# Experts on tokens sorted by expert, in a decoder layer of two attentions and a mixture of eight experts

## The diff under test

- The routing of each block yields a one-hot row per token (`oh`), from which matmuls with a triangle and with ones count each token's rank within its expert. POOL scatters the token's row (128 values, its score, its number) with an indirect DMA into `bkt`, a table in DRAM with room for 1,024 rows of each expert. SyncE fills that table with empty rows (4.3 MB) during the first attention.
- When all are scattered, 15 tiles of 128 rows are computed: the first 128 rows of each expert, and 7 tiles for what goes beyond them. Which tiles these are is worked out on the chip (`past_m`, `full`, `sel`), their rows are gathered by an indirect DMA and go once through DRAM (`gen`), and their weights are addressed by registers. Each tile is stored with an indirect DMA to its tokens' rows.
- The hidden layer, the second layer and the third layer norm leave `phase_bc`. The exponential of the gates goes from POOL to ACT, the scaling to `x2` too; the routing is a single matmul with `w_red` and `wg` multiplied beforehand.
- `turnover` is replaced by written-out orders for each engine: the last block's projections (`phase_a(ITEMS + 2)`) now stand within step 2 of `phase_bc`, not behind step 3. On SyncE's queue the value loads of a step stand ahead of the last Q and K store, and `vtm` is loaded in the step after.

```diff
 # TensorE, phase_bc
-                if live(h):
-                    for k in range(2):
-                        need(pe, "gl_done", h, k + 1, 2)
-                        for n in range(2):
-                            mm = pe.matmul(ps[:, 4 + n, :], gl[:, k, :], w2[:, k, n * 4:(n + 1) * 4, :], ...)
-                    for e in range(E):
-                        mm = pe.transpose(ps[:, 2 + e // 4, (e % 4) * P:(e % 4 + 1) * P], xm[:, e, :], ident[:, :])
-                        for e in range(E):
-                            pe.matmul(hid, w1[:, e, k * P:(k + 1) * P], xmT[:, e, :], start=(e == 0), stop=False)
+                if live(q6):
+                    need(pe, "oh_done", q6)
+                    need(pe, "pos_done", q6 - 1)
+                    counts(q6)
+                    pe.matmul(ps[:, 7, P:P + E], tri[:, :], oh[:, q6, :], start=False, stop=True).then_inc(sem("rank_done"), 1)
...
-            turnover(phase_a, phase_bc)
+            phase_a(ITEMS + 1, 1, between=lambda: phase_bc(1, 1))
+            phase_bc(2, 0, between=lambda: phase_a(ITEMS + 2, 0))
+            phase_bc(3, 1)
...
+            for t in range(TILES + 2):
+                if t + 1 < TILES:
+                    x_tr(t + 1)
+                if t < TILES:
+                    hidden(t)
+                if t > E and t - 1 < TILES:
+                    g_tr(t - 1)
+                if 0 < t <= E:
+                    second(t - 1)
+                if t < OVER:
+                    wreg.append(pe.value_load(wcol[0:1, t:t + 1], min_val=0, max_val=(E - 1) * 512))
+                if t - 2 >= E:
+                    second(t - 2)
 # GpSimd
+            def scatter(r):
+                need(pool, "x2_done", r)
+                need(pool, "score_done", r)
+                need(pool, "pos_done", r)
+                pool.indirect_dma_start(bkt, bass.IndirectOffsetOnAxis(pos[:, r:r + 1], 0), x2[:, r, :], None, ...).then_inc(sem("bkt_in"), 16)
...
+            for k, (lo, hi) in enumerate(SETS):
+                for t in range(lo, hi):
+                    if t == hi - 1 and k + 1 < len(SETS):
+                        set_rstd(k + 1)
+                    tile_store(t)
 # SyncE
+            for s in range(4, ITEMS):
+                phase_a(s, s % 2)
+                fill(2 * (s - 4))
+                fill(2 * (s - 4) + 1)
...
-            phase_b(3, 1)
-            phase_a(ITEMS + 2, 0)
-            phase_b(4, 0)
-            phase_a(ITEMS + 3, 1)
+            load_qk(3, 1)
+            phase_a(ITEMS + 2, 0)
+            phase_b(3, 1)
+            load_qk(4, 0)
+            phase_b(4, 0)
+            load_qk(5, 1)
+            phase_a(ITEMS + 3, 1)
...
+            sp.wait_ge(sem("bkt_in"), 16 * ITEMS)
+            for t in range(0, E, 2):
+                sp.dma_start(xt[:, t, :], bkt[bass.ds(t * CAP, P), :]).then_inc(sem(f"xt_in{t}"), 16)
 # VectorE, a tile
+            def tile_sum(t):
+                dve.wait_ge(sem("o_done"), t + 1)
+                dve.scalar_tensor_tensor(out=y3[:, t, :], in0=ps[:, 4 + t % 2, 0:C], scalar=xt[:, t, C:C + 1], in1=xt[:, t, 0:C],
+                                         op0=ALU.mult, op1=ALU.add).then_inc(sem("y3_done"), 1)
+                dve.bn_stats(...); dve.bn_aggr(...); dve.tensor_scalar(...)
```

More of the change, by code:

```diff
@@ L24 @@
 G = 16
+OVER = ITEMS - 1
+TILES = E + OVER
+SLOTS = E * OVER
+ROW = C + 2
+CAP = ITEMS * P
+FAR = 1000000
+RUN = 8
+RUNS = OVER * P // RUN
+S_TILE, S_RUNS, S_TRI, S_EXP = 4, 4 + OVER, 4 + OVER + RUNS, 4 + OVER + RUNS + SLOTS
+SLOT_W = S_EXP + 3 * E
 EPS = 1e-5
@@ L38 @@
 WARM_UP = 10
+FILLERS = 8
+SETS = ((0, 2), (2, 5), (5, 8), (8, 11), (11, 13), (13, 15))
+SET_OF = [k for k, (lo, hi) in enumerate(SETS) for _ in range(lo, hi)]
 R_SPLIT = ((0, 1), (1, 4), (4, 8))
@@ L73, in const_tables @@
     prio = np.tile(np.arange(E, 0, -1, dtype=np.float32), (P, 1))
-    return {"c_left": left, "c_right": right.reshape(R0, H * SEQ), "c_prio": prio}
+    e_of, m_of = np.repeat(np.arange(E), OVER), np.tile(np.arange(1, OVER + 1), E)
+    slot = np.zeros((SLOTS, SLOT_W), np.float32)
+    slot[:, 0] = CAP * e_of + P * m_of
+    slot[:, 1] = slot[:, 0] / RUN
+    slot[:, 2] = 1.0
+    slot[:, 3] = (F + C + C) * e_of
+    slot[:, S_TILE:S_RUNS] = np.arange(1, OVER + 1)
+    slot[:, S_RUNS:S_TRI] = np.repeat(np.arange(1, OVER + 1), P // RUN)
+    slot[:, S_TRI:S_EXP] = np.arange(SLOTS)[:, None] <= np.arange(SLOTS)[None, :]
+    slot[:, S_EXP:] = e_of[:, None] == np.tile(np.arange(E), 3)[None, :]
+    tri = (np.arange(P)[:, None] < np.arange(P)[None, :]).astype(np.float32)
+    base = np.tile(np.arange(E, dtype=np.float32) * (CAP // P), (P, 1))
+    fill = np.zeros((P, ROW), np.float32)
+    fill[:, C + 1] = np.full(P, FAR, np.int32).view(np.float32)
+    ids = (np.arange(ITEMS)[None, :] * P + np.arange(P)[:, None]).astype(np.int32)
+    run = (np.arange(P, dtype=np.float32) % (P // RUN) + FAR)[:, None]
+    part = np.zeros((3 * E, E + 3), np.float32)
+    part[np.arange(3 * E), np.tile(np.arange(E), 3)] = 1.0
+    part[np.arange(3 * E), E + np.repeat(np.arange(3), E)] = 1.0
+    return {"c_slot": slot, "c_route": np.concatenate([prio, base, run, tri], axis=1), "c_part": part, "c_fill": fill, "c_ids": ids,
+            "c_left": left, "c_right": right.reshape(R0, H * SEQ)}
 def build(nc, a, out):
@@ L118, in build @@
         ob = sb("ob", [P, C])
[L119 to L133, removed]
+        wg_in = sb("wg_in_sb", [G, C + E])
+        wg_sq = sb("wg_sq", [G, E])
+        ones16 = sb("ones16", [G, P])
+        wg_m = sb("wg_m", [C, E])
+        wg_r = sb("wg_r", [C, E])
+        wR = sb("wR", [C, E])
+        w12 = sb("w12", [P, E * (F + 2 * C)])
+        b1T = sb("b1T", [P, E, 2])
+        bf = sb("bf", [3 * E, F + C])
+        pick = sb("pick", [3 * E, E + 3])
+        bfa = sb("bfa", [3 * E, F + C], BF16)
+        bfb = sb("bfb", [3 * E, F + C], BF16)
+        bfc = sb("bfc", [3 * E, F + C], BF16)
+        bfr = sb("bfr", [3 * E, F + C])
+        bfs = sb("bfs", [3 * E, F + C], BF16)
+        exp_s = sb("exp_s", [3 * E, E], BF16)
+        exp_g = sb("exp_g", [3 * E, OVER], BF16)
+        route = sb("route", [P, 2 * E + 1 + P])
+        slot = sb("slot", [SLOTS, SLOT_W])
+        gen = nc.dram_tensor("gen", [OVER * P, ROW], FP32, kind="Internal").ap()
         nhalf = sb("nhalf", [P, 1])
@@ L238, in steps @@
                 body(s, s % 2)
[L240 to L247, removed]
         def rows(t):
@@ L447, in phase_b @@
                         pool.tensor_tensor(pB[:, heads, :], sB[:, heads, :], over(mB[:, heads], SEQ), ALU.subtract).then_inc(sem("pB_done"), 1)
[L448 to L454, removed]
+                if between:
+                    between()
+                if live(q):
+                    scatter(q)
                 if live(b):
@@ L638, in _, with counts, phase_bc @@
             steps(2, ITEMS + 1, phase_a)
-            pe.wait_ge(sem("zeroed"), 5)
-            def phase_bc(s, par):
+            pe.wait_ge(sem("zeroed"), 4)
+            def counts(t):
+                pe.matmul(ps[:, 7, P:P + E], onesb[:, :], baseb[:, :], start=True, stop=False)
+                for g in range(t):
+                    pe.matmul(ps[:, 7, P:P + E], onesb[:, :], oh[:, g, :], start=False, stop=False)
+            def phase_bc(s, par, between=None):
                 b, c, d = s - 1, s - 2, s - 4
-                f, g, h = s - 4, s - 5, s - 6
+                r, q6 = s - 5, s - 6
                 if s == 1:
@@ L682, in phase_bc @@
                             mm.then_inc(sem("PTB_done"), 1)
+                if between:
+                    between()
+                if live(r):
+                    need(pe, "x2_done", r)
+                    need(pe, "x2T_ev", r - 1)
+                    pe.transpose(ps[:, 1, 0:P], x2[:, r, 0:C], ident[:, :]).then_inc(sem("x2T_tr"), 1)
                 if live(d):
@@ L755, in _ @@
-            turnover(phase_a, phase_bc)
-            pe.wait_ge(sem("ffn_in"), 16 * 6)
+                if live(r):
+                    need(pe, "x2T_ev", r)
+                    need(pe, "oh_done", r - 1)
+                    need(pe, "pos_done", r - 1)
+                    if r == 0:
+                        pe.wait_ge(sem("wR_done"), 1)
+                    pe.matmul(ps[:, 7, 0:E], x2T[:, :], wR[:, :], start=True, stop=True).then_inc(sem("logit_done"), 1)
+            phase_a(ITEMS + 1, 1, between=lambda: phase_bc(1, 1))
@@ L760, in _, with keep_busy @@
+            pe.matmul(ps[:, 7, E:2 * E], ones16[:, :], wg_sq[:, :], start=True, stop=True).then_inc(sem("wR_mm"), 1)
             for s in range(4, ITEMS + 6):
                 phase_bc(s, s % 2)
+            def keep_busy(n):
+                for k in range(n):
+                    pe.matmul(ps[:, 3, :], bl[:, :], br[:, 0, 0:512], start=True, stop=True)
+            pe.wait_ge(sem("place"), 2 * ITEMS)
+            counts(ITEMS - 1)
+            pe.matmul(ps[:, 7, P:P + E], onesb[:, :], oh[:, ITEMS - 1, :], start=False, stop=True).then_inc(sem("count_done"), 1)
```

(206 more changed lines are left out.)

542 lines of the change are left out of this document (261 added, 281 removed).

## The program it belongs to

```python
x = layernorm(x + attn(x))            # 16 heads, causal, alibi; x is (16, 64, 128)
x = layernorm(x + xattn(x, ctx, side))  # 16 heads of 8; softmax(QK + side) * side
# experts: 8, hidden 256, each token uses one
x_red = x @ w_red
wg_n = wg / maximum(norm(wg, axis=1), 0.0001)
gates = softmax(x_red @ wg_n.T)
scores, idx = max(gates), argmax(gates)
h = gelu((x @ W1[e] + b1[e]) at e = idx, approximate=False)
o = (h @ W2[e] + b2[e]) at e = idx
x = layernorm(x + o * scores)
```

## Where the time went without the edit

| | |
|---|---|
| median of 3 runs | 290.13 us (288.68 to 290.17) |
| the profiled execution | 288.39 us |
| its span | 286.6 us |
| PE (TensorE) busy | 258.5 us, 90% |
| DVE (VectorE) busy | 190.6 us, 67% |
| ACT (ScalarE) busy | 121.2 us, 42% |
| POOL (GpSimd) busy | 93.3 us, 33% |
| mean granted clock of TensorE | 0.949 |
| DMA | 68670 packets, 16.31 MB |

### Profiler output for the unedited kernel

One profiled execution on the slowest core, in us unless ns is written; L12 is line 12 of the kernel. 1 busy time (PEld: TensorE's weight loads), 2 busy tenths in 40 slices (PEclk: granted clock), 3 DMA queues, 4 the chain that ended last, 5 costly groups with the idle time before them and its releaser, 6 DMA issues.

```text
span 286.6 us, 5284 instructions
## 1 busy us (share of the span) xinstructions
PE 258.5 (90%) x1905; PEld 185.7 (65%) x1905; DVE 190.6 (67%) x523; ACT 121.2 (42%) x248; POOL 93.3 (33%) x103
## 2 busy tenths in 40 slices
PE   7899898999999999998835889999999998989990
PEld 4677373838384847557734877878697767667660
DVE  1568475758585848557684693987789665857725
ACT  2120514353536353586664646654744423212210
POOL 7002403030303030336660773736546222331200
PEclk9599999999999999999795679999988999999998
DMA  4942204101101016606423596006021001000000
GB/s 152 325 146 64 105 1 155 45 24 47 52 17 57 11 57 91 95 9 122 68 23 90 70 121 80 15 0 81 13 21 19 14 14 21 10 10 2 9 9 9
DMA packets 68670, 16.31 MB, mean 57 GB/s; under 512 B 61171, under 2 KB 66783, under 8 KB 68389
## 3 DMA queue, kind: packets, MB, share of 16 engines
q1 hardware_dynamic: 67748, 14.85, 25.3%
q10 hardware_dynamic: 896, 1.14, 1.1%
HBM read 11.16 MB, written 4.82 MB: 56 GB/s over the span
## 4 chain that ended last, share of the span: by engine, by line
PE 52%; issue 18%; DVE 11%; POOL 7%; ACT 6%; DMA 3%; SPq 2%; POOLq 0%; ACTq 0%; DVEq 0%
PE ps L736 10%; PE ps L706 7%; PE ps L518 6%; PE ps L559 5%; PE ps L573 4%; POOL nA L429 3%; PE ps L697 3%; PE ps L529 3%; PE ps L549 3%; POOL nB L460 2%; DVE sA L957 2%; PE ps L738 2%; PE ps L660 2%; DMA qk<-qk_scr 2%; ACT spare L858 1%
## 5 line engine op out<-in xcount | busy, mean ns | idle before, releaser
L429 POOL TENSOR_TENSOR nA<-eA,iA 128x1024 f32<-128x1024 f32 x8 | 15.5, 1934 | 81.5 <-DVE iA L960 73.6
L736 PE MATMUL ps<-spare,w 128*128 128x128 f32 x256 | 32.6, 281 | 1.9 <-ACT spare L858 1.7
L736 PEld LDWEIGHTS ps<-spare,w 128*128 128x128 f32 x256 | 29.8, 191 | 5.1 <-issue 4.7
L529 PE MATMUL ps<-mT,xTa 128*64 128x512 f32 x128 | 29.2, 597 | 2.2 <-DVE zs L953 2.2
L789 ACT ACTIVATE Zs<-ps 128x512 f32<-128x512 f32 x32 | 18.8, 596 | 26.5 <-PE ps L529 26.5
L421 POOL TENSOR_TENSOR rs<-ve,nhalf 128x1 f32<-128x1 f32 x24 | 13.5, 562 | 49.0 <-DVE ve L939 49.0
L706 PE MATMUL ps<-w,gl 128*128 128x512 f32 x64 | 29.0, 596 | 0.0
L518 PE MATMUL ps<-xTa,gT 128*128 128x128 f32 x224 | 26.4, 276 | 0.0
L518 PEld LDWEIGHTS ps<-xTa,gT 128*128 128x128 f32 x224 | 25.6, 192 | 1.0 <-issue 1.0
L447 POOL TENSOR_TENSOR pA<-sB,mB 128x512 f32<-128x512 f32 x16 | 16.7, 1044 | 18.4 <-DVE mB L1039 18.4
L460 POOL TENSOR_TENSOR nB<-eA,mk 128x512 f32<-128x512 f32 x16 | 20.3, 1290 | 4.6 <-ACT eA L851 4.4
(11 more groups left out here) (156 smaller groups left out, 477.5 us busy)
## 6 DMA issues: line engine op xcount, KB each, us to landing
qk_scr<-qk SPq DMA_DIRECT2D x8, 384.0 KB, 2.5
qk<-qk_scr SPq DMA_DIRECT2D x16, 192.0 KB, 4.0
w<-in_w SPq DMA_DIRECT2D x2, 1024.0 KB
wq<-in_wq SPq DMA_DIRECT2D x2, 258.0 KB, 3.8
wk<-in_wk ACTq DMA_DIRECT2D x2, 256.0 KB, 3.6
xTa<-in_xT SPq DMA_DIRECT2D x2, 256.0 KB, 4.0
wv<-in_wv SPq DMA_DIRECT2D x1, 512.0 KB, 4.9
xn<-in_x_n SPq DMA_DIRECT2D x1, 512.0 KB, 6.1
```

Of the source, the lines that this page charges most:

```text
L429: pool.tensor_tensor(nA[:, par, :].rearrange("p (h k) -> p h k", k=SEQ), eA[:, :, :], over(iA[:, :], SEQ), ALU.mult).then_inc(sem("nA_done ...
L529: mm = pe.matmul(ps[w * SEQ:(w + 1) * SEQ, k, :], xTa[:, j, b * SEQ:(b + 1) * SEQ], mT[:, w, n * 4:(n + 1) * 4, :], start=True, stop=True)
L736: pe.matmul(hid, w1[:, e, k * P:(k + 1) * P], xmT[:, e, :], start=(e == 0), stop=False)
```

## A guess before measuring

TensorE was taken to set the pace in the second half. Last scores at 189 us, serial way to 221, tiles 24, end 5: 250; outside the span 1.8: 252; allowance 6: 258 us, between 245 and 274 us.

## Timing with the edit

The edit saved 8.4% of the run time.

The changed kernel takes 268.56 us (median of 10 runs, 265.14 to 271.58) beside 290.35 us before (10 runs): ratio 0.9162, with an interval of 0.9122 to 0.9202. That is 22 us less by the medians and 24 us by the ratio. The ratio is taken over undisturbed runs, so it is a little lower than that of the two medians. Run again beside the last experiment the ratio was 0.925 (0.9172 to 0.9328).

What follows compares the result with a forecast made beforehand.

Steps and rivals of the forecast that it cites:

- The forecast's reading of the chain: Second half of the kernel: expert matmuls, busy 32.6 and 29.0 us, all on the chain of waits from 174 us on.
- The turnover: Between first and second attention: the last block's projections come earlier, worth some 7 us.
- The steps: Second attention without expert work: TensorE 6 to 7, DVE about 7, POOL 5 to 6 us and a scatter, chained; 9 us.
- The 189 us: Second attention: the scores of the last block start at about 189 us, not at 211 us.
- The serial way from the last scores to the first tile: 189 to 221 us: two steps 12, values through DRAM 7, projection, norm and routing 7, last scatter 4, first load 2 us.
- The tiles: After 221 us: fifteen tiles at 1.6 us each, DVE's sum, moments and norm setting the pace; 24 us.
- The end: After the tiles: the last power (0.55 us), norm and store take 5 us, to 250 us.
- its rival: POOL's indirect stores take 3 us or more each, the 4.3 MB fill delays first attention's loads; about 292 us, held unlikely.
- The allowance of 6 us: Whole kernel: 6 us added for waits in serial stretches and a lower granted clock, which the sum leaves out.
- the forecast's 252 us: Whole kernel: the stages' sum of 250 us with the 1.8 us outside the span, before the added 6 us.

Runs made afterwards that it cites:

- the last experiment: The changed kernel with one swap on SyncE's queue, the last Q and K store ahead of block 5's Q and K load: 269.51 us, ratio 0.9315.

## Review

### Why the prediction was right in its size, and where its sum was off

Forecast were 258 us, between 245 and 274 us, faster. Measured were 268.6 us beside 290.4 us before, a ratio of 0.916, and 0.925 when it was run again. The times by stage below are of a trace with a span of 261.3 us (its execution took 263.2 us, the shortest of this kernel's); a second trace of the same kernel with 266.9 us is named where it differs.

- **The main cause of the measured outcome.** The expert work left the attention's steps, where TensorE set the pace. The three steps from the fifth block's scores to the last block's took 46.3 us before and 23.3 us after (26.6 us in the second trace). That is 23.0 of the 25.3 us by which the span got shorter (19.7 of 19.7 us in the second trace). The expert matmuls went from 61.6 us of TensorE's busy time to 21.5 us. Two runs part this from the new order of the turnover. With the sorted experts and the old order the three steps took 26.9 us and the kernel 0.954 of the time before. With the dense experts and the new order they took 49.7 us and the kernel 0.999. The simpler routing and the exponential on ACT came with the sorted experts and were not tried apart from them.
- **The forecast's reading of the chain.** It said that all 61.6 us of the dense expert matmuls are on the chain of waits. In that chain 28.0 and 20.6 us of them stand, 49 us in all; the rest is covered by other work. The conclusion, that TensorE sets the pace there, holds.
- **The turnover, forecast as worth 7 us ahead of the steps.** This step failed. The fifth block's scores came at 163.2 us (164.8 us in the second trace) beside 164.7 us before. In the dense kernel the new order gained nothing (0.9992). In the sorted kernel it is worth 8 to 11 us, but as a delay avoided: with the old order the fifth block's scores came at 173.1 us, 8.4 us later than before the change. That 7 is near 8 to 11 is luck. Where that delay comes from stays open; the later place of the attention output's reload, which cost 5 us in the dense kernel, was not tried apart in the sorted one.
- **The steps, forecast at 9 us each with the last block's scores at 189 us.** The steps took 7.8 us on average (8.9 us in the second trace), and the last scores came at 186.5 and 191.4 us. The 9 us were about right. The 189 us agree partly by luck: from the fifth scores before (164.7 us), 7 us earlier and three steps of 9 us on, the forecast's own terms give 184.7 us. It does not say where the 4 us more come from; they make up for most of what the turnover did not bring. The reason was incomplete as well. It counted the engines, but loads by DMA (of Q and K in the first trace, of the attention output in the second) make up about a fifth of the chain in these steps, and the DMA engines' busy share was 1.01 from 150 to 180 us (0.61 before). A wait of 5.42 us for Q and K stood in the chain; one of 5.52 us stood in it before, too. Whether DMA limits the new steps was not tried.
- **The serial way from the last scores to the first tile, forecast at 32 us (189 to 221 us).** It took 37.3 us (186.5 to 223.8 us). In this drain TensorE's granted clock was 0.59 from 200 to 220 us and 0.50 behind it, the lower of its two levels, 1.2 GHz. The values' matmuls took 3.6 us there (granted clock 0.54), against 2.0 us at full clock. The eight filler matmuls ahead of the tiles (`keep_busy`, whose result nobody reads) took 3.5 us at the lower level, and the first tile's transpose started as they ended, at 223.8 us. How much earlier it could have started without them was not tried. Its rows were loaded from 220.2 us on, and such a load takes a median of 2.4 us to land, so I estimate about 1 us.
- **The tiles, forecast at 24 us at DVE's pace of 1.6 us.** From the first transpose to the last sum were 28.5 us. The pace was TensorE's: 1.36 us for a first tile and 1.97 us for one beyond. With eight and seven that makes 24.7 us. Of the rest 1.9 us are TensorE's start, and 1.9 us lie between its last matmul (250.4 us) and the last sum, as DVE waited 1.1 us for POOL's power of the tiles before. The size of the steady part was right, the engine that sets it was wrong.
- **The end, forecast at 5 us.** This was the worst term for its size: 9.0 us. It named the power, the norm and one store, and left out that POOL's indirect stores queue: 1.0 us each, 1.3 us apart, with the powers among them. With plain stores from SyncE's queue in their place, which do not put the rows where they belong, the end took 4.7 us and the kernel 263.0 us. The forecast had POOL's stores and the table's fill as its rival (3 us or more each, 292 us); a store took a third of that, and at the end they cost 4 us. What the scatters and the fill cost in the steps was not tried apart.
- **The allowance of 6 us** for waits and the lower clock was too small beside what these terms missed: 5.3 us in the drain, 4.5 us in the tiles, 4.0 us at the end, less 2.5 us that the scores were early, 11.3 us in all. With them the forecast's 252 us come to 263.3 us, the time of this trace (263.2 us). The median is 5 us above it, as the second trace is, where the last scores came 5 us later. Why these two differ is not known.

The Trainium skill, DMA: Bandwidth & Descriptors, section SWDGE vs HWDGE vs iDMA, has it that a GpSimd core computes the descriptors of its DMAs in software, while SyncE's are made in hardware. This case's traces agree: each indirect store is 1.0 us of POOL's busy time, and with the stores on SyncE's queue POOL's busy time fell from 102.6 us to 87.3 us.

### What to carry to other kernels

What a reordering is worth depends on the kernel that it is put into, so test it together with the change beside it: the same order measured 0.9992 in the dense kernel and 3 to 4% in the sorted one. Set the start of one and the same instruction side by side in all traces: here it showed that the order brought nothing beside the kernel before, and only took back a delay of the new one. A pipeline that is cut into "all of this, then all of that" pays for its drain and refill; count that path serially, at the lower clock that TensorE had in it. In the end of a kernel look for an engine that has both small steps of the chain and the stores: here the stores held the end for 4.3 us.

### What the runs showed of the hardware that was not expected

- The issues of loads on SyncE's queue took longer behind a pile of transfers. The four loads of Q and K behind the last two table fills (1 MB) took 6.11 us to issue, against 3.33 us in the kernel before, where no fills stand ahead. This is SyncE's timeline of the changed kernel:

```profile
109.81 0.90 SPq L391 DMA_DIRECT2D bkt<-xt  x2
110.76 6.11 SPq L405 DMA_DIRECT2D qk<-qk_scr  x4
```

- The same kernel had its last scores at 186.5 and at 191.4 us in two traces, with a granted clock of 0.83 and 0.72 from 120 to 150 us. Ahead of 120 us it was 1.00 in both.
